# Halves of 256 columns for the matmuls of two dense products and one mixing, with one product kept at 512

## The diff under test

feed0_part gets an argument, whole, which runs a product as one matmul of 512 columns; feed0_end sets it for its first product (k = 2, low x high) in every tile. All three products of mix0 run as two matmuls of 256 columns, over the two halves. feed1 takes a list of column slices and runs each of its 8 products once for each slice: 16 matmuls of 256 columns for a usual tile, and for the last tile, as before, 8 for each half. The weights are loaded again for each half. The semaphore that a function raises goes with its last matmul. mix1 and the other engines' programs stay.

```diff
--- before.py
+++ after.py
@@ -560,8 +560,8 @@
             high_sum(CHUNKS - 1)
             low_sum(CHUNKS - 1)
 
-            def feed0_part(slot, xt, a, k, start=False, stop=False):
-                for half, columns in enumerate(halves):
+            def feed0_part(slot, xt, a, k, start=False, stop=False, whole=False):
+                for half, columns in enumerate([slice(0, T)] if whole else halves):
                     last = nc.tensor.matmul(z_ps[slot % PAIR][:, columns], xt[:, slot % PAIR, k * P:(k + 1) * P], a[:, k, columns],
                                             start=(start and half == 0), stop=stop, skip_group_check=True)
                 return last
@@ -583,7 +583,7 @@
                 for k in (2, 3):
                     if first:
                         pe.wait_ge(a_low_ready, k + 1)
-                    feed0_part(slot, xt_low, a_high, k)
+                    feed0_part(slot, xt_low, a_high, k, whole=(k == 2))
                     for a in (a_high, a_low):
                         last = feed0_part(slot, xt_high, a, k, stop=(k == 3 and a is a_low))
                 last.then_inc(fed0, 1)
@@ -594,11 +594,14 @@
                 if not first:
                     pe.wait_ge(x1_ready, tile)
                 for part in range(2):
-                    nc.tensor.matmul(f0_ps[:, :], blocks0[:, slot, part, :], z_high[:, slot % PAIR, :],
-                                     start=(part == 0), stop=False)
+                    for half, columns in enumerate(halves):
+                        nc.tensor.matmul(f0_ps[:, columns], blocks0[:, slot, part, :], z_high[:, slot % PAIR, columns],
+                                         start=(part == 0 and half == 0), stop=False, skip_group_check=True)
                 pe.wait_ge(z_low_ready, tile + 1)
-                nc.tensor.matmul(f0_ps[:, :], blocks0[:, slot, 0, :], z_low[:, slot % PAIR, :],
-                                 start=False, stop=True).then_inc(mixed0, 1)
+                for columns in halves:
+                    last = nc.tensor.matmul(f0_ps[:, columns], blocks0[:, slot, 0, :], z_low[:, slot % PAIR, columns],
+                                            start=False, stop=True, skip_group_check=True)
+                last.then_inc(mixed0, 1)
 
             def mix1(tile, slot, early=False):
                 pe.wait_ge(x1_ready, tile + 1)
@@ -609,15 +612,18 @@
                                             blocks1[:, slot, :], start=True, stop=True)
                 last.then_inc(mixed1, 1)
 
-            def feed1(tile, slot, to=f1_ps[:, :], columns=slice(0, T)):
+            def feed1(tile, slot, to=f1_ps, columns=halves):
+
                 pe.wait_ge(y_high_ready, tile + 1)
                 for k in range(CHUNKS):
-                    nc.tensor.matmul(to, y_high[:, slot % PAIR, k * P:(k + 1) * P], b_sign[:, k, columns],
-                                     start=(k == 0), stop=False)
+                    for n, part in enumerate(columns):
+                        nc.tensor.matmul(to[:, halves[n]], y_high[:, slot % PAIR, k * P:(k + 1) * P], b_sign[:, k, part],
+                                         start=(k == 0 and n == 0), stop=False, skip_group_check=True)
                 pe.wait_ge(y_low_ready, tile + 1)
                 for k in range(CHUNKS):
-                    last = nc.tensor.matmul(to, y_low[:, slot % PAIR, k * P:(k + 1) * P], b_sign[:, k, columns],
-                                            start=False, stop=(k == CHUNKS - 1))
+                    for n, part in enumerate(columns):
+                        last = nc.tensor.matmul(to[:, halves[n]], y_low[:, slot % PAIR, k * P:(k + 1) * P], b_sign[:, k, part],
+                                                start=False, stop=(k == CHUNKS - 1), skip_group_check=True)
                 last.then_inc(fed1, 1)
 
             feed0_begin(0, 0, early=True, first=True)
@@ -654,7 +660,7 @@
             pe.wait_ge(out_ready, TILES - 2)
             feed1(TILES - 2, 2)
             for half in range(2):
-                feed1(TILES - 1, 3, end_ps[half], halves[half])
+                feed1(TILES - 1, 3, a_ps[half], [halves[half]])
 
 
 INPUTS = ["x", "x_t", "kinds", "L0_cond_weights", "L0_ffn_W_base", "L0_ffn_b_base", "enc", "coefs", "masks",
```

## The computation

```python
def mixed(x, kind, weights):            # per sample, over its 32 channels
    return einsum('bct,bcd->bdt', x, weights[kind])

def ffn0(x):                            # all of it linear in x
    base = einsum('bsd,od->bso', x, W_base) + b_base
    decoded = sum over both (enc, coefs * mask) of (x @ enc.T) @ (coefs * mask).T, for 3 experts
    update = (inverse real Fourier transform of decoded).sum(over the experts)
    return base + update * 0.5

def ffn1(x):
    return scale * (x @ (kernel * 2.0 - 1.0))

x = x + ffn0(mixed(x, itok_B_0_15, L0_cond_weights))
x = x + ffn1(mixed(x, itok_B_0_30, L1_cond_weights))
```

## Where the time went without the edit

| | us |
|---|---|
| median of 3 runs | 219.19 |
| lowest, highest | 219.11, 219.65 |
| profiled execution, its own time | 219.81 |
| its span, first to last instruction | 218.0 |
| TensorE busy within the span | 213.1 |

### One profiled run, no edit

One profiled execution on the slowest core, in us unless ns is written; L12 is line 12 of the kernel. 1 busy time (PEld: TensorE's weight loads), 2 busy tenths in 40 slices (PEclk: granted clock), 3 DMA queues, 4 the chain that ended last, 5 costly groups with the idle time before them and its releaser, 6 DMA issues.

```text
span 218.0 us, 4565 instructions
## 1 busy us (share of the span) xinstructions
PE 213.1 (98%) x1441; PEld 191.6 (88%) x1441; DVE 122.5 (56%) x216; ACT 125.2 (57%) x395; POOL 111.6 (51%) x133
## 2 busy tenths in 40 slices
PE   7999999999999999999999999999999999999985
PEld 2879999999999999999999999999999999999964
DVE  4676555545665554456655554566555455665443
ACT  2467765555666555556665555566655555666340
POOL 3677866655445666454446664554566645423100
PEclk9999999999999999999999999999999999999999
DMA  6991054433334444423244444333444432331112
GB/s 181 327 355 60 9 155 155 147 117 118 123 102 148 150 149 148 134 74 142 103 150 150 148 149 131 83 134 106 150 150 147 150 120 97 125 109 48 50 48 96
DMA packets 18042, 28.58 MB, mean 131 GB/s; under 512 B 3146, under 2 KB 5066, under 8 KB 18034
## 3 DMA queue, kind: packets, MB, share of 16 engines
q1 hardware_dynamic: 15360, 26.73, 36.4%
q0 software_dynamic: 2048, 1.05, 2.3%
q10 hardware_dynamic: 626, 0.70, 1.1%
HBM read 20.09 MB, written 8.39 MB: 131 GB/s over the span
## 4 chain that ended last, share of the span: by engine, by line
PE 96%; ACT 1%; DVE 1%; issue 0%
PE z_ps L565 41%; PE a_ps L608 13%; PE f_ps L619 13%; PE f_ps L615 13%; PE f_ps L597 7%; PE f_ps L600 3%; PE f_ps L512 2%; PE a_ps L518 1%; ACT blocks L311 0%; PE a_ps L619 0%; PE a_ps L615 0%; PE z_ps L512 0%; DVE a_low L465 0%; PE a_ps L546 0%; ACT a_high L347 0%
## 5 line engine op out<-in xcount | busy, mean ns | idle before, releaser
L235 POOL DMA_INDIRECT gathered<-in_L_cond_weights,row_now x56 | 54.6, 975 | 13.0 <-issue 8.9
L448 DVE TENSOR_TENSOR y_low<-a_ps,y_high 128x512 fp32r<-128x512 f32 x32 | 22.1, 692 | 67.2 <-ACT y_high L330 67.2
L330 ACT ACTIVATE y_high<-a_ps 128x512 fp32r<-128x512 f32 x32 | 19.2, 599 | 70.0 <-PE a_ps L608 70.0
L565 PE MATMUL z_ps<-a_high,xt_high 128*128 128x256 f32 x256 | 50.6, 279 | 0.2 <-DVE a_low L465 0.2
L565 PE MATMUL z_ps<-a_low,xt_high 128*128 128x256 f32 x256 | 50.4, 279 | 0.0
L242 POOL TENSOR_TENSOR x<-x_in,bias 128x512 f32<-128x512 f32 x32 | 40.9, 1280 | 14.9 <-DVE xt_low L407 11.0
L565 PE MATMUL z_ps<-a_high,xt_low 128*128 128x256 f32 x256 | 47.7, 289 | 0.0
L565 PEld LDWEIGHTS z_ps<-a_high,xt_high 128*128 128x128 f32 x256 | 41.1, 188 | 3.1 <-issue 0.5
L565 PEld LDWEIGHTS z_ps<-a_low,xt_high 128*128 128x128 f32 x256 | 38.9, 188 | 0.0
L565 PEld LDWEIGHTS z_ps<-a_high,xt_low 128*128 128x128 f32 x256 | 36.7, 190 | 0.1
L311 ACT ACTIVATE blocks<-mix_parts 32x64 fp32r<-32x64 f32 x128 | 32.6, 255 | 3.1
(11 more groups left out here) (66 smaller groups left out, 180.3 us busy)
## 6 DMA issues: line engine op xcount, KB each, us to landing
x_in<-in_x SPq DMA_DIRECT2D x32, 256.0 KB, 3.0
xt_in<-in_x_t SPq DMA_DIRECT2D x31, 256.0 KB, 2.7
out_x<-x SPq DMA_DIRECT2D x31, 256.0 KB, 2.0
gathered<-in_L_cond_weights,row_now POOLq DMA_INDIRECT x56, 2.5
w_sb<-in_L_ffn_W_base SPq DMA_DIRECT2D x3, 256.0 KB, 6.6
basis_sb<-in_fourier_basis SPq DMA_DIRECT2D x1, 258.0 KB, 3.7
w_sb<-in_L_ffn_W_base ACTq DMA_DIRECT2D x1, 256.0 KB, 6.6
xt_in<-in_x_t ACTq DMA_DIRECT2D x1, 256.0 KB
```

Source lines behind the costliest of these rows:

```text
L235: nc.gpsimd.indirect_dma_start(gathered[:, slot, layer, :], None, mix_rows[layer], IndirectOffsetOnAxis(rows[:, layer:layer + 1].bitcast(u ...
L448: nc.vector.tensor_tensor(out=y_low[:, slot % PAIR, :], in0=y_ps[slot % PAIR][:, :], in1=y_high[:, slot % PAIR, :].bitcast(f32), op=ALU.su ...
L565: last = nc.tensor.matmul(z_ps[slot % PAIR][:, columns], xt[:, slot % PAIR, k * P:(k + 1) * P], a[:, k, columns], start=(start and half == ...
```

## On the chip

Run time went down by 0.86%.

| | before | after |
|---|---|---|
| median of 5 runs, us | 219.11 | 217.48 |
| lowest, highest | 218.78, 219.65 | 216.98, 217.74 |
| ratio, 95% interval | | 0.9914, 0.9893 to 0.9934 |
| profiled execution: its time, its span | 219.81, 218.0 | 217.19, 215.3 |

The kernel is faster: by 0.9% by the ratio, by 1.6 us by the medians. The forecast was 215.6, 3.6 us faster, with a range from 214.8 to 219.3. The sign held, and the time lies in the range, which reached up to no change and so says little. The gain is about half of what was forecast, and the forecast's own range, which ended at 216.5, missed.

A forecast was written before the change was run, and what follows sets the result against it. The prediction took TensorE's start-to-start distances as the bound. Gains of 0.12 us a tile over 28 tiles (3.36 us), with 0.11 and 0.10 after them, made 3.6 us, giving 215.6 us, range 214.8 to 219.3.

The forecast's parts named there:

- the forecast's own range: Whole kernel: 214.8 to 216.5 us, the upper end with the pace at 114 to 115 ns.
- TensorE's starts are the time: TensorE, busy 213.1 of 218.0 us: the time is the sum of distances from one matmul's start to the next.
- the forecast gain of 0.116 us a tile: Steady tiles: sum of feed1 0.044, mix0 0.019, feed0_begin 0.048 and feed0_end 0.005, taken as 0.12.
- Two paces, and two halves cheaper than a 512 only at the fast one: 256-column products: two halves take 228 ns fast or 235 slow; feed1's halves gain 0.044 us a tile fast, lose 0.024 slow.
- The first rival: Slow pace holds behind the 512 after mix1: 0.069 us a tile longer, 1.9 us in all, 221.1 us; chance 0.20.
- feed0_begin gains without being edited: feed0_begin, no longer behind a 512: fast pace carried over from feed1 and mix0, gaining 0.048 us a tile, the largest term.
- mix0: mix0, 3 matmuls of 512 become 6 of 256: a gain of 0.019 us a tile, at the slow pace a loss of 0.007.
- nothing in the trace of before takes the fast pace away except a 512 or a stop: Reason for taking feed0_begin's upper bound: the fast pace passes between lines and moving tiles in feed0_end and at kernel's end.
- The single 512: First product of feed0_end behind mix1: 0.317 us against 0.32, taken as 0 gain, and leaves the fast pace.
- behind the fp32 mixing the 256s always settled at 114: feed0_end behind mix1: 256s of every tile of before settled at 114 ns, so the fast pace was taken.
- The tail: After the 28 tiles: feed1, mix0 and feed0_begin once more 0.11 us, and the last tiles' stages 0.10.
- The rule of the Trainium skill: Warm distance N/2.4 plus 2.5 ns: 512 takes 215.8 ns, two 256s 218.4, so the kernel lands near 219.9 us.

The follow-up runs named there:

- run 9: Changed kernel with unused gaps that move z_high and z_low from 224 to 160 within 512 bytes of a partition: ratio to before 0.9830, tile 6.113 us.
- run 2: Changed kernel with mix0 and feed1 put back to 512 columns, keeping only the single 512 behind mix1: ratio to before 1.0021, tile 6.247 us.
- run 1: Changed kernel with the first product of feed0_end in two halves as well, so no single 512: ratio to before 1.0089, tile 6.280 us.
- run 4: Changed kernel with feed1 put back to 512 columns, keeping the single 512 and mix0 in halves: ratio to before 0.9976, tile 6.213 us.
- run 7: Changed kernel with mix0's weights taken from a_high instead of blocks0, leaving out part of layer 0; profile alone: tile 6.223 us on the mean.
- run 6: Changed kernel with mix0's moving operand taken from a_high instead of z, leaving out part of layer 0; profile alone: tile 6.113 us.
- run 12: Changed kernel with gaps placing the moving tiles at 0 and the weights at 64 within 512 bytes: ratio to before 0.9851, tile 6.113 us.
- run 10: Changed kernel with gaps placing all moving tiles at 0, the weights staying at 224: ratio to before 1.0024, tile 6.260 us.
- run 3: Changed kernel with mix0 put back to 512 columns, keeping the single 512 and feed1 in halves: ratio to before 0.9943, tile 6.193 us.
- run 8: Changed kernel with mix0 moved between feed0_begin and mix1, VectorE's residual moved accordingly: ratio to before 0.9914, tile 6.153 us.

## Afterwards

### Why the prediction was right, and where it was not

*That TensorE's starts are the time* held, to within some 0.9 us. Over the kernels above, the tile and the ratio mostly go together: 28 tiles of run 9 are 3.6 us shorter than those of before, the ratio gives 3.7; run 2's are 0.2 longer and the ratio gives 0.5; run 1's are 1.1 longer, its ratio gives 2.0. Of the forecast gain of 0.116 us a tile, 0.087 came.

*Two paces, and two halves cheaper than a 512 only at the fast one*: right. feed1 gained 0.05 us a tile for a forecast of 0.044, and in run 1, at the slow pace, it takes 1.88, more than the 1.86 of its 512s. The first rival's price for the slow pace was 1.9 us. Run 1, which is slow behind mix1, is 1.1 us longer by its tiles; that its ratio gives 2.0 is luck, since feed0_begin was fast there.

*feed0_begin gains without being edited*: the size was right, 0.04 for 0.048, the way was not. The prediction had the fast pace carried over from feed1 and mix0. In the changed kernel mix0 lies between them at 118 ns, and feed0_begin comes back to the fast pace by its fourth matmul. In run 1 feed1 and mix0 are both slow ahead of it, in run 4 feed1 has its 512s and mix0 is slow, and behind both feed0_begin is as fast. What it takes here is mix0's halves; with other weights for them, in run 7, it is fast behind slow ones and slow behind fast ones. Only in run 6, run 9 and run 12 is the pace carried over as forecast. So the largest term came out partly by luck.

*mix0*: this is the term that failed. A gain of 0.019 was forecast, and it lost 0.007, at 118 ns. With the slow first three of feed0_begin that is 0.034 us a tile, 1.0 us in 28 tiles. The step behind it was that "nothing in the trace of before takes the fast pace away except a 512 or a stop". In before no half with z as its moving tile stood at the fast pace, so the trace could not show it; run 6 (another moving tile) and run 9 (z moved by 448 bytes) have mix0 fast.

*The single 512*: taken for nothing in time and fast in what it leaves. Both held, except in the first tile, behind a stop, which cost another 0.08 us. But the reason given, that behind the fp32 mixing the 256s always settled at 114, was wrong. In the steady tiles of before feed0_begin ahead of it was slow; once it is fast, two halves settle at 118 (run 1). Without the 512 the change would have been a loss, and the argument of the prediction would have called it a gain.

*The tail.* The tail gave 0.06 for 0.21. About 0.08 of what is missing is mix0, slow in its last three tiles, and 0.05 is feed0_end of tile 31, where the 512 behind mix0 left the slow pace.

*The rule of the Trainium skill* that the prediction cites (page "TensorE: Matmul & The Clock Gate", section "Back-to-back issue gap"; N/2.4 + 2.5 ns) led to its estimate of 219.9, and that did not come true: a 256 takes 113 ns or 118 by its neighbours, a 512 233, and two halves were the cheaper at the fast pace. The section gives the formula for isolated matmuls, so the prediction took it further than it says. The Trainium skill, page "TensorE: Matmul & The Clock Gate", section "Step-by-step: what each phase is for", also has the moving operand and the weights read by two independent ports, so that a load takes nothing of the read bandwidth from the matmul beside it. The changed kernel and run 9 differ by the places of tiles alone and by 0.04 us a tile, run 10 and run 12 by 0.147; whether loads and streams meet at a port, the runs don't show.

### What to carry to other kernels

Where loads and matmuls take turns without a gap, read the distance from start to start, for each stage: the same matmul can have two prices, and which it has can hang on what ran ahead of it. Try where the operands lie as well: a gap of a few hundred bytes ahead of one tile was worth 0.04 us a tile here, on top of the 0.087 of the rewrite into halves. What it would do to the kernel before, without the halves, was not run. And test a pattern of edits apart, since one of them alone, or all but one, can be a loss.

### What the runs showed of the hardware that was not expected

- A 256-column fp32r matmul with its own load takes 113.3 or 117.7 ns at a granted clock of 1.00, and either holds for 40 matmuls and more; a 512 takes 230 to 237, on the mean 233, more than twice the fast 256.
- In the steady tiles two such halves behind the fp32 mixing turned the pace round in three kernels. A single 512 left a fast one fast, and a slow one fast in three kernels (runs 2, 3 and 8) and slow in a fourth (run 7). Behind a stop of 0.2 us it left either (slow in the changed kernel, fast in run 4).
- The place of the moving and the weights' tiles in their partition changes the pace: in the steady tiles 113.3 ns with 160 and 224 or with 0 and 64 bytes, 116.6 on the mean with 0 and 224 (run 10), 117.8 for mix0 with 224 and 224 in the changed kernel. Why stays open.
